# Another order of ScalarE's work in the attention units, and a down product in rounded parts in the last MoE phase

**Trace summary.** The page is one execution under the profiler, slowest core; times in us unless marked ns, Lnnn a source line. Parts: engine busy times, 40 slices in busy tenths (PEclk is TensorE's granted clock), DMA queues, the critical chain, the costliest instruction groups (busy, mean ns, idle before and its releaser), DMA issues.

```text
span 838.6 us, 13371 instructions
## 1 busy us (share of the span) xinstructions
PE 812.8 (97%) x4371; PEld 552.5 (66%) x4371; DVE 476.2 (57%) x1383; ACT 417.8 (50%) x762; POOL 446.2 (53%) x429
## 2 busy tenths in 40 slices
PE   4999999999999999999999999999999999999998
PEld 4876666777667666665666666656566576666664
DVE  6766536394846555335555757576755756545331
ACT  2434565656556343324666676756555562434221
POOL 5284655466654645376555444354545457565453
PEclk9799999999999999999999999999999999999999
DMA  9213030314423142441334131322213042424241
GB/s 317 83 50 102 1 101 1 100 65 159 134 70 100 53 145 57 139 123 41 80 95 114 42 98 44 97 49 54 64 41 90 28 150 69 148 71 145 70 154 46
DMA packets 44868, 75.27 MB, mean 90 GB/s; under 512 B 8992, under 2 KB 9632, under 8 KB 44672
## 3 DMA queue, kind: packets, MB, share of 16 engines
q1 hardware_dynamic: 44656, 74.42, 29.8%
q10 hardware_dynamic: 144, 0.01, 0.0%
HBM read 56.11 MB, written 1.51 MB: 69 GB/s over the span
## 4 chain that ended last, share of the span: by engine, by line
PE 87%; DVE 7%; ACT 2%; issue 2%; DMA 1%; SPq 0%; ACTq 0%; DVEq 0%
PE Y L945 21%; PE B L870 11%; PE B L872 11%; PE B L871 11%; PE B L1552 5%; PE B L1571 3%; PE B L1533 3%; PE B L1539 3%; PE B L1532 2%; PE T L1351 2%; DVE mxh L1832 2%; PE T L962 1%; DVE xhat L1815 1%; DMA CT<-in_ctx_t 1%; PE Y L1475 1%
## 5 line engine op out<-in xcount | busy, mean ns | idle before, releaser
L1213 POOL TENSOR_TENSOR shared<-shared,bcs 128x512 f32<-128x512 f32 x192 | 247.7, 1295 | 213.8 <-DVE shared L1249 189.4
L1249 DVE TENSOR_TENSOR shared<-shared,B 128x512 f32<-128x512 f32 x204 | 139.9, 687 | 222.5 <-PE B L872 182.9
L1085 ACT ACTIVATE shared<-B 128x512 f32<-128x512 f32 x204 | 121.7, 598 | 251.7 <-PE B L872 250.9
L945 PE MATMUL Y<-shared,down_lo 128*128 128x512 f32 x408 | 207.5, 594 | 0.0
L1772 POOL TENSOR_TENSOR shared_r<-shared_r,const 128x512 fp32r<-128x512 f32 (+1 forms) x128 | 115.6, 933 | 79.5 <-PE B L1533 37.4
L1832 DVE TENSOR_REDUCE mxh<-B 128x4 fp32r<-128x512 f32 (+1 forms) x128 | 78.7, 618 | 83.8 <-PE B L1533 82.7
L1709 ACT COPY shared<-B 128x512 f32<-128x512 f32 (+1 forms) x128 | 64.6, 505 | 59.8 <-PE B L1552 59.8
L1699 ACT ACTIVATE shared<-B 128x512 f32<-128x512 f32 (+1 forms) x128 | 69.4, 543 | 49.4 <-PE B L1539 47.9
L945 PEld LDWEIGHTS Y<-shared,down_lo 128*128 128x128 f32 x408 | 72.5, 190 | 21.4 <-issue 9.5
L870 PE MATMUL B<-shared_r,gate_hi 128*128 128x512 f32 x102 | 81.0, 795 | 0.0
L870 PE MATMUL B<-x_lo_r,gate_hi 128*128 128x512 f32 x102 | 75.7, 742 | 0.0
(11 more groups left out here) (317 smaller groups left out, 1398.2 us busy)
## 6 DMA issues: line engine op xcount, KB each, us to landing
bcs<-wrow SPq DMA_DIRECT2D x96, 256.0 KB, 3.7
shared_r<-shared_r SPq DMA_DIRECT2D x256, 64.0 KB, 2.0
bcs<-wrow SPq DMA_DIRECT2D x128, 128.0 KB, 3.0
gate_lo<-in_moe SPq DMA_DIRECT2D x9, 256.0 KB, 5.3
up_lo<-in_moe SPq DMA_DIRECT2D x9, 256.0 KB, 6.0
down_lo<-in_moe SPq DMA_DIRECT2D x9, 256.0 KB, 3.7
small<-in_small SPq DMA_DIRECT2D x1, 1372.5 KB, 12.0
X<-in_x SPq DMA_DIRECT2D x4, 256.0 KB, 5.2
```

Source lines behind the costliest of these rows:

```text
L945: nc.tensor.matmul(Y[:], w_raw[2][:, at:at + P], hid[(n0 + c) % HIDDEN], start=(i == 0), stop=(i == m["NC"] - 1))\
L1085: nc.scalar.activation(sg[(n0 + n) % ACTIVE], B[n % GATES][:], ACT.Silu).then_inc(sem("sg_ready"), 1)
L1213: gp.tensor_tensor(hid[(n0 + n) % HIDDEN], hid[(n0 + n) % HIDDEN], bcs[(PLACE.k0[p] + r // m["PER"]) % BROADCAST], ALU.mult)\
L1249: nc.vector.tensor_tensor(hid[(n0 + n) % HIDDEN], sg[(n0 + n) % ACTIVE], up[:], ALU.mult)\
```

**Old kernel.**

| what | before |
|---|---|
| median of 3 executions | 839.27 us (838.12 to 840.56) |
| the profiled execution, its own time | 840.37 us |
| its span in the trace | 838.6 us |
| granted TensorE clock, mean | 0.992 of full speed |
| busy: TensorE, VectorE, ScalarE, GpSimd | 812.8, 476.2, 417.8, 446.2 us |
| chain of waits: share that is TensorE, VectorE, ScalarE | 87%, 7%, 2% |

**Reference program.**

```python
    def _L3_ffn_ref(hidden_states, gate_w, gate_bias, w_gate, w_up, w_down, sh_gate, sh_up, sh_down):
        ...
        combine = (jax.nn.one_hot(tki, E, dtype=tkw.dtype) * tkw[..., None]).sum(1)
        g = jax.nn.silu(jnp.einsum('th,eih->tei', h, w_gate))
        u = jnp.einsum('th,eih->tei', h, w_up)
        routed = jnp.einsum('tei,ehi->th', g * u * combine[:, :, None], w_down)
        sg = jax.nn.silu(h @ sh_gate.T)
        shared = sg * (h @ sh_up.T) @ sh_down.T
        return (routed + shared).reshape(B, S, Hd)
    x = x + jnp.tanh(g_xattn[0]) * _L0_xattn_ref(_layernorm(x, axis=-1), ctx_1024)
    x = x + jnp.tanh(g_ffn[0]) * _L0_ffn_ref(_layernorm(x, axis=-1), ...)
    ...
    x = x + jnp.tanh(g_xattn[3]) * _L3_xattn_ref(_layernorm(x, axis=-1), ctx_1024, ctx_1024, ...)
    x = x + jnp.tanh(g_ffn[3]) * _L3_ffn_ref(_layernorm(x, axis=-1), ...)
    return x
```

**Modification.** In the attention units ScalarE's work beside the units (the emptying of the banks T and Y, among others) is taken one place earlier: behind the exponential of unit n comes the side work of step n + 1, and then the copy of unit n - 1's transposes. Side work of the slot phase keeps its place except in steps 1, 2 and 14. In phase 7 the down product of the chunks 5 to 16 of groups 1, 2 and 3 is made of three fp32r matmuls; for these chunks the routing weight is multiplied into the silu, VectorE writes the product back into the up bank, ScalarE copies it rounded into `hid_hi`, and VectorE subtracts that from the bank into `hid_low`. The up product has four banks in this phase. ScalarE and GpSimd make the rounded down weights and their rest in three pieces during groups 0 and 1.

```diff
@@ build
+        WHOLE, HIGHS = 5, 10
+        late = Area()
+        down_hi = late.at_tile(15, [P, (MOE[7]["NC"] - WHOLE) * P], shared_r)
+        hid_hi = [late.at_tile(18 + i, [P, TG], shared_r) for i in range(HIGHS)]
...
+        hid_low = [shared_r[:, hid_at + i * TG:hid_at + (i + 1) * TG] for i in range(HIDDEN)]
@@ class Stream
+                self.ups = UPS if ride else UPS + 1
+                self.split = {}
+                for n, (G, i) in enumerate(self.chunks):
+                    p, g = self.groups[G]
+                    if p == 7 and g > 0 and i >= WHOLE:
+                        self.split[n] = len(self.split) + 1
...
+            def upper(self, n):
+                return B[GATES + n % self.ups]
@@ stream_down
+            if c in run.split:
+                for q, (a, _) in enumerate(PIECES[p]):
+                    if (g, i) == (1, a):
+                        pe.wait_ge(sem("down_lo_ready"), q)
+                at, w = i * P, (i - WHOLE) * P
+                hi, lo = hid_hi[run.split[c] % HIGHS], hid_low[(n0 + c) % HIDDEN]
+                pe.wait_ge(sem("hid_lo_ready"), run.split[c])
+                nc.tensor.matmul(Y[:], down_hi[:, w:w + P], lo, start=False, stop=False)
+                nc.tensor.matmul(Y[:], down_hi[:, w:w + P], hi, start=False, stop=False)
+                nc.tensor.matmul(Y[:], w_lo[2][:, at:at + P], hi, start=False, stop=(i == m["NC"] - 1))\
+                    .then_inc(sem("down_mm") if i < m["NC"] - 1 else sem("y_ready"), 1)
+                return
@@ stream_pe
-                    if n >= UPS:
-                        pe.wait_ge(sem("product_ready"), n0 + n - UPS + 1)
+                    if n - run.ups in run.split:
+                        pe.wait_ge(sem("hid_lo_ready"), run.split[n - run.ups])
+                    elif n >= run.ups:
+                        pe.wait_ge(sem("product_ready"), n0 + n - run.ups + 1)
@@ stream_act
+            def high(n):
+                act.wait_ge(sem("product_ready"), n0 + n + 1)
+                k = run.split[n]
+                if k > HIGHS:
+                    freed = next(c for c in run.split if run.split[c] == k - HIGHS)
+                    H, i = run.chunks[freed]
+                    after_down(act, *run.groups[H], i)
+                nc.scalar.copy(hid_hi[k % HIGHS], run.upper(n)[:]).then_inc(sem("hid_hi_ready"), 1)
...
-                if i == LAG and G > 0:
+                if i == LAG and G > 0 and n - 2 not in run.split:
                     result_act(act, run.groups[G - 1][0], run.step(G) - 1)
...
                 nc.scalar.activation(sg[(n0 + n) % ACTIVE], B[n % GATES][:], ACT.Silu).then_inc(sem("sg_ready"), 1)
+                if i == LAG - 1 and n - 1 in run.split:
+                    result_act(act, run.groups[G - 1][0], run.step(G) - 1)
+                if n - 1 in run.split:
+                    high(n - 1)
+                if p == 7 and n in DOWN_ACT:
+                    q = DOWN_ACT[n]
+                    act.wait_ge(sem(f"raw1_{q}"), 96)
+                    nc.scalar.copy(down_hi[:, down_piece(q)], w_raw[2][:, piece(7, q)])\
+                        .then_inc(sem("down_hi_ready"), 1)
...
+        DOWN_ACT = {9: 1, 11: 2, 13: 3}
+        DOWN_POOL = {18: 1, 22: 2, 26: 3}
@@ stream_pool
-                    pool.wait_ge(sem("product_ready"), n0 + n + 1)
-                    gp.tensor_tensor(hid[(n0 + n) % HIDDEN], hid[(n0 + n) % HIDDEN],
+                    if n in run.split:
+                        pool.wait_ge(sem("sg_ready"), n0 + n + 1)
+                        by_weight = sg[(n0 + n) % ACTIVE]
+                    else:
+                        pool.wait_ge(sem("product_ready"), n0 + n + 1)
+                        by_weight = hid[(n0 + n) % HIDDEN]
+                    gp.tensor_tensor(by_weight, by_weight,
                                      bcs[(PLACE.k0[p] + r // m["PER"]) % BROADCAST], ALU.mult)\
                         .then_inc(sem("weighted"), 1)
+                if p == 7 and n in DOWN_POOL:
...
+                    gp.tensor_tensor(w_lo[2][:, c], w_raw[2][:, c], down_hi[:, down_piece(q)].bitcast(F32),
+                                     ALU.subtract).then_inc(sem("down_lo_ready"), 1)
@@ stream_dve
+            def low(n):
+                dve.wait_ge(sem("hid_hi_ready"), run.split[n])
+                H, i = run.chunks[n - HIDDEN]
+                after_down(dve, *run.groups[H], i)
+                nc.vector.tensor_tensor(hid_low[(n0 + n) % HIDDEN], run.upper(n)[:],
+                                        hid_hi[run.split[n] % HIGHS].bitcast(F32), ALU.subtract)\
+                    .then_inc(sem("hid_lo_ready"), 1)
...
+                if n - 1 in run.split:
+                    low(n - 1)
+                up = run.upper(n)
+                if n in run.split:
+                    dve.wait_ge(sem("weighted"), PLACE.r0[p] + g * MOE[p]["NR"] + i - MOE[p]["SHARED"] + 1)
+                    dve.wait_ge(sem("upper_mm"), n0 + n + 1)
+                    nc.vector.tensor_tensor(up[:], sg[(n0 + n) % ACTIVE], up[:], ALU.mult)\
+                        .then_inc(sem("product_ready"), 1)
+                else:
...
@@ heads_act
+        OF_PE = (1, 2, 14)
+
         def heads_act(act):
-            for n in range(ALL + 3):
+            def step(n):
                 c, t = divmod(n, NU)
                 if c < CYCLES:
                     at = steps_of(c)
...
                     if t == 9 and c > 0:
                         result_act(act, group(c - 1)[0], S4 + c - 1)
+                    if t in OF_PE:
+                        slots_act(act, c, t)
+
+            for n in range(ALL + 3):
+                c, t = divmod(n, NU)
+                if c < CYCLES and t not in OF_PE:
                     slots_act(act, c, t)
                 if n == REST + 2:
                     result_act(act, 3, S4 - 1)
...
                     nc.scalar.activation(es[n % 2][0:w, 0:4 * w], SC[n % 2][0:w, 0:4 * w], ACT.Exp,
                                          scale=SCALEH).then_inc(sem("heads_es_ready"), 1)
+                step(n + 1)
                 u = n - 1
```

More of the change, by code:

```diff
@@ L313, in weights_both, with down_piece @@
                 weights_lo(pool, nc.gpsimd, p, q, k, f"w_lo{p}")
+        WHOLE, HIGHS = 5, 10
+        late = Area()
+        down_hi = late.at_tile(15, [P, (MOE[7]["NC"] - WHOLE) * P], shared_r)
+        hid_hi = [late.at_tile(18 + i, [P, TG], shared_r) for i in range(HIGHS)]
+        def down_piece(q):
+            a, b = PIECES[7][q]
+            return slice((a - WHOLE) * P, (b - WHOLE) * P)
         area0 = Area()
@@ L558, in build @@
         bcs = [sb(f"bcs{i}", [P, TG])[:] for i in range(BROADCAST)]
+        hid_at = area1.at
         hid = [area1.tile([P, TG]) for i in range(HIDDEN)]
+        hid_low = [shared_r[:, hid_at + i * TG:hid_at + (i + 1) * TG] for i in range(HIDDEN)]
         x_hi0, x_hi0_r = two_views("x_hi0", [P, TG])
@@ L996, in stream_pe @@
                         .then_inc(sem("gated_mm"), 1)
-                    if n >= UPS:
-                        pe.wait_ge(sem("product_ready"), n0 + n - UPS + 1)
+                    if n - run.ups in run.split:
+                        pe.wait_ge(sem("hid_lo_ready"), run.split[n - run.ups])
+                    elif n >= run.ups:
+                        pe.wait_ge(sem("product_ready"), n0 + n - run.ups + 1)
                     elif p == 1 and n == 2:
                         pe.wait_ge(sem("p0_updated"), 2)
-                    product(B[GATES + n % UPS][:], 1, slice(at, at + P), x_hi[g % 2], x_lo[g % 2])\
+                    product(run.upper(n)[:], 1, slice(at, at + P), x_hi[g % 2], x_lo[g % 2])\
                         .then_inc(sem("upper_mm"), 1)
@@ L1117, in stream_act @@
                     weights_hi(act, 3, *SPLIT_ACT[n])
+            if len(run.chunks) - 1 in run.split:
+                high(len(run.chunks) - 1)
             if run is STREAMS[1]:
@@ L1211, in stream_pool @@
                     pool.wait_ge(loaded, count)
-                    pool.wait_ge(sem("product_ready"), n0 + n + 1)
-                    gp.tensor_tensor(hid[(n0 + n) % HIDDEN], hid[(n0 + n) % HIDDEN],
+                    if n in run.split:
[5 more added lines that the diff above has]
+                    gp.tensor_tensor(by_weight, by_weight,
                                      bcs[(PLACE.k0[p] + r // m["PER"]) % BROADCAST], ALU.mult)\
                         .then_inc(sem("weighted"), 1)
+                if p == 7 and n in DOWN_POOL:
+                    q = DOWN_POOL[n]
+                    c = piece(7, q)
+                    pool.wait_ge(sem("down_hi_ready"), q)
+                    after_down(pool, 7, 0, PIECES[7][q][1] - 1)
+                    gp.tensor_tensor(w_lo[2][:, c], w_raw[2][:, c], down_hi[:, down_piece(q)].bitcast(F32),
+                                     ALU.subtract).then_inc(sem("down_lo_ready"), 1)
                 H = run.hook("stats", n - 1)
@@ L1242, in stream_dve @@
                     st.restart()
```

(11 more changed lines are left out.)

**Forecast.** TensorE was taken to set the pace of the last MoE phase. From 839.3 us: 5.6 less for the down product, 2.0 more for VectorE's loop and last chunk, 2.0 less in attention, about 833.7 us; range 829.5 to 838.0.

**Effect.** The kernel now needs 1.0% less time.

The changed kernel takes 830.96 us (median of 4, 829.68 to 832.20) against 839.91 us for the kernel before (median of 4): 8.95 us less, a ratio of 0.9897 with a 95% interval of 0.9871 to 0.9923.

The account below looks back on a forecast made before the run.

Parts of the forecast that it names:

- The down product: Last MoE phase: three rounded products take about 0.70 us instead of 0.86, 0.155 us less for each of 36 chunks, 5.6 us.
- The penalty of VectorE's longer loop: Last MoE phase: VectorE falls behind beside routing, costing 1.5 us in groups 1 and 2, plus 0.5 us for the last chunk.
- The strongest way to the other side: VectorE's loop lasts 2.6 us in 24 chunks beside routing; without attention gain, about 844 us; slower by over 0.3%: chance 0.07.
- The attention units: TensorE's gaps, 4.1 us behind maxima and 1.9 behind exponentials: banks emptied earlier let VectorE take maxima sooner, 2 us back.

**Why the prediction was right, and which of its terms were off.**

The forecast was 833.7 us, faster; measured were 830.96 us, 8.95 us less than before, inside the range of 829.5 to 838.0 us. The main cause is the one that was named: TensorE sets the pace of the last MoE phase, and its down product became cheaper. With that part of the change alone the kernel took 835.13 us against 840.98 us, 5.9 us less, and in all profiled executions the stretch from the last attention maximum to the last result is 160.1 or 160.2 us with it, 162.0 us with it and one bank less, and 166.2 us without it: 6.1 us. The rest of the miss of 2.7 us is mostly a cost of 2.0 us that was taken off and did not come.

- *The down product, 5.6 us.* Right in mechanism and nearly in size. The forecast took 0.70 us instead of 0.86 us for each of 36 chunks, 0.155 us apiece; the stretch shows 6.1 us, 0.17 us apiece. A chunk of rounded products lasts 2.08 us where the old ones last 2.24 to 2.27 us.
- *The penalty of VectorE's longer loop, 2.0 us.* This is the step that failed: "I take off 1.5 us for groups 1 and 2 and 0.5 us for the last chunk's longer way to its down product". It was nothing. In phase 7 TensorE has no wait at all for the product, the copy or the subtraction. The loop of product, copy and subtraction was put at 2.1 to 2.2 us, at or above TensorE's pace; where VectorE catches up it lasts 1.95 us (products at 740.25, 742.20 and 744.15 us in the changed kernel), below the pace of 2.08 us, so a lag is made good again. That there would be a lag was foreseen rightly, though it is one stall and not some tenths in each chunk: beside the end of the routing VectorE took 4.44 us from one product to the next. The fourth bank of the up product holds all of it: with three banks phase 7 took 162.0 us instead of 160.1 us, and the kernel 834.44 us. At the end the last subtraction is over at 822.8 us and the last down product starts at 824.7 us, so that the longer way costs nothing either. The strongest way to the other side, a loop of 2.6 us in 24 chunks, fell with it.
- *The attention units, 2.0 us.* Net about right, and that is luck. The forecast read it off TensorE's waits of 4.1 us behind the maxima and 1.9 us behind the exponentials, and those did not shrink: up to 600 us they are 1.5 and 1.9 us in both kernels, and behind that the waits for the maxima grew from 2.6 to 4.6 us. The new order took 3.6 us off the stretch from the first attention maximum to VectorE's seventh normalisation there, the last but one (245.9 to 242.3 us in the traces of before and of the change; 242.2 or 242.3 us in all five kernels with the new order). Between 510 and 535 us the gain comes in steps of 0.2 to 0.3 us around the side work. Some of them stand in the list of waits: in the traces with the old order TensorE waits 0.4 to 0.6 us in all for ScalarE's copies of slot-phase banks (`bcs`), in those with the new order not at all. That the other steps are earlier emptied banks too is argued from the order, not shown. Alone the order made the kernel 4.8 us faster (835.97 us against 840.98 us).
- *What was not foreseen: it is given back behind the seventh normalisation.* In the changed kernel VectorE's last normalisation met GpSimd's masking head on: 4.05 us instead of 1.11 us for four instructions, TensorE idle for 3.56 us, and then at 1.2 instead of 2.4 GHz for some 5 us (1.35 us and some 3.4 us in the kernel before); the stretch from the seventh normalisation to the last attention maximum grew from 40.5 to 43.9 us. That the collision is the cause of the long instructions is shown by one wait of GpSimd that keeps the two apart: 1.10 us, the clock at full speed, and 829.41 us in all, 3.2 us less by the ratios (give or take 2.7 us) and 5.1 us less in that stretch of the trace. The kernel before has the collision in part (2.56 us) and gains 3.8 us (give or take 1.4 us) by the same wait. The order alone, which also has 2.56 us, gained nothing by it (834.87 us, ratio 0.9944, against 0.9943 without), so that the price of the collision is shown for the whole change and for the kernel before, and not as a constant. How deep the two collide is not set by the order alone: the order by itself had 2.56 us, the whole change, with the same program in these units, 4.05 us. VectorE's last normalisation waits for GpSimd's reciprocal root, and ahead of that root GpSimd has another row of masking, which waits for copies of the keys by DMA: this row starts 3.9 us after the first copy in the kernel before, 4.5 us in the order alone, and 5.5 us in the whole change (there the profile names a matmul of the scores as the last thing waited for, and not a copy). Each is one execution; whether others of the same kernel differ is not known.

Open: how much of the 8.95 us is the order's share. By subtraction of phase 7's 6.1 us it is 2.9 us; alone it measured 4.8 us (3.4 to 6.1), and beside the wait of GpSimd 0.9 us more than that wait alone, with an interval of about 1.5 us on each of the two. The traces say 3.6 us or more gained up to the seventh normalisation and 0.6 to 3.6 us given back behind it, by how VectorE and GpSimd meet and where the clock falls in that execution. So neither plain account holds: the order's gain is not wholly given back, since the order alone is faster, and it does not simply add to phase 7's, since the two parts measured alone (4.8 and 5.9 us) sum to 10.7 us, above the 8.95 us of both together, though not clear of the noise.

**What to carry to other kernels.**

Where one engine sets the pace, price a change by that engine's start-to-start times and ask of the others only whether their lag, summed over the longest stretch, exceeds the slack of the buffers; here one more bank was worth 1.9 us and made a 4.4 us stall of VectorE free, because VectorE's loop was 0.13 us a chunk shorter than TensorE's pace and could catch up. An engine that is brought forward arrives at its neighbours' work at another moment: look behind the place of the gain for what it now collides with, and compare stage by stage between marks that the change does not touch. A wait that keeps VectorE's short normalisation apart from a long row of GpSimd instructions leaves GpSimd idle for 1.2 to 2.0 us; by the medians it was worth some 3 to 4 us in two kernels and nothing in a third, so it has to be measured in the kernel at hand.

**What the runs showed of the hardware.**

- VectorE's normalisation (128x128, fp32, from one place on the chip to another) and GpSimd's masking (128x512) take turns, and VectorE waits in full: four instructions take 1.10 us apart from GpSimd, and 4.05 us beside four GpSimd instructions of 4.03 us, one for one. The Trainium skill, page "SBUF — State Buffer", section "SBUF: two separate sides", says that the two engines' shared ports are an exclusive lock that is held for a whole instruction and not a split of the bandwidth. The trace agrees: 1.01 us for each VectorE instruction is the time of one GpSimd instruction (4.03 us over 4). GpSimd did not slow down: its four took 4.04 us when kept apart.
- How deep the collision goes hangs on tenths of a microsecond: where VectorE had to wait for GpSimd's reciprocal root (0.63 and 0.64 us), both then started together and it was 4.05 us; where VectorE started 0.4 us ahead of GpSimd, it was 2.56 us, in three traces.
- The granted clock falls in other places in other executions, also where the kernels are the same: from 25 to 30 us, ahead of anything that the change touches, it was 0.50 in three traces and 0.99 or 1.00 in five, and the former reach the first attention maximum 1.1 to 2.5 us later. That is 2.3 us of the difference between the traces of before and after. A single pair of traces is therefore not enough for a difference of this size.
